# A wavelet convolution on one Trainium2 core: another order of the transposes, X's parts counted apart, and weight tiles issued between stores

## The edit

Five orders are changed.

- TensorE puts the transposes of ch+1 later: groups 0 and 1 after `own(ch, 2)` in place of after `own(ch, 0)`, groups 2 and 3 after `own(ch, 3)` in place of before it, groups 4 and 5 before `own(ch, 4)` in place of after it. Groups 0 and 1 use banks 1 and 0 where they used 0 and 1, and `haar_2` no longer waits for an evacuation of ch+1.
- ScalarE does `high_1` before the first normalisation, and all of `high_t` 0 to 3 after the third.
- VectorE takes four of the eight statistics pieces at the head of the period, before `low_1`; `low_t` 0 and 1 move behind `final(ch, 2)`, `low_t` 4 and 5 ahead of `final(ch, 4)`.
- Each quarter of an `X` slot has a semaphore of its own, and a piece of the statistics waits for its quarter alone.
- SyncE issues `TW0` at the period's head as before, `TW2` after the first store and `TW1` after the second store and the first load; before, all three came at the head.

The constant `LOAD` and the declaration of `x_in` change with it (`x_in = [[sem(f"x_in{s}{q}") for q in range(PARTS)] for s in range(SLOTS)]`).

```diff
@@ -174,7 +174,7 @@
         def pair(ch, v):
             return (UNITS * ch + v) % 2
 
-        S_OF = {"h1a": 0, "h1b": 1, "t0": 0, "t1": 1, "h2": 0, "t2": 1, "t3": 0, "t4": 1, "t5": 0, "t6": 1}
+        S_OF = {"h1a": 0, "h1b": 1, "h2": 0, "t0": 1, "t1": 0, "t2": 1, "t3": 0, "t4": 1, "t5": 0, "t6": 1}
 
         def s_bank(g):
             return S[S_OF[f"t{g}"]]
@@ -202,7 +202,7 @@
                 s = ch % SLOTS
 
                 wait(sp, stored[q], (ch - SLOTS + 1) * 16)
-                sp.dma_start(X[0:P, s, q * PART:(q + 1) * PART], plane(x, place, q)).then_inc(x_in[s], 16)
+                sp.dma_start(X[0:P, s, q * PART:(q + 1) * PART], plane(x, place, q)).then_inc(x_in[s][q], 16)
 
             def store_part(ch, q, place):
                 s = ch % SLOTS
@@ -213,28 +213,29 @@
                     wait(sp, xadd_done, at(PARTS, ch, q + 1))
                 sp.dma_start(plane(out, place, q), X[0:P, s, q * PART:(q + 1) * PART]).then_inc(stored[q], 16)
 
-            def load_tw(ch):
+            def load_tw0(ch):
                 b = ch % 2
-                place = [ch * n for n in TABLE]
-
 
                 wait(sp, o_done, at(UNITS, ch, -UNITS))
                 for r2 in range(4):
-                    src = bass.AP(table[0], place[0], [[PX, 32], [1, PX]])
+                    src = bass.AP(table[0], ch * TABLE[0], [[PX, 32], [1, PX]])
                     sp.dma_start(TW0[32 * r2:32 * r2 + 32, b, 2 * r2 * 48:2 * r2 * 48 + PX], src).then_inc(tw_in[b], 16)
 
-                def half_tile(tile, lv, half, row):
-
-                    n = PX + EDGE
-                    src = bass.AP(table[lv], place[1], [[PXE, 32], [EDGE, 2], [1, n]])
-                    sp.dma_start(tile[64 * half:64 * half + 64, b, row * 48:row * 48 + n], src).then_inc(tw_in[b], 16)
-
+            def half_tile(ch, tile, lv, half, row):
+
+                b, n = ch % 2, PX + EDGE
+                src = bass.AP(table[lv], ch * TABLE[lv], [[PXE, 32], [EDGE, 2], [1, n]])
+                sp.dma_start(tile[64 * half:64 * half + 64, b, row * 48:row * 48 + n], src).then_inc(tw_in[b], 16)
+
+            def load_tw1(ch):
+                wait(sp, l1_done, at(1, ch, -1))
+                for half in range(2):
+                    half_tile(ch, TW1, 1, half, 4 * half)
+
+            def load_tw2(ch):
                 wait(sp, l2_done, at(1, ch, -1))
                 for half in range(2):
-                    half_tile(TW2, 2, half, 0)
-                wait(sp, l1_done, at(1, ch, -1))
-                for half in range(2):
-                    half_tile(TW1, 1, half, 4 * half)
+                    half_tile(ch, TW2, 2, half, 0)
 
             sp.dma_start(WCf.rearrange("c (l n) -> c l n", l=LV),
                          wconv_w.rearrange("l (c s) a b -> c l (s a b)", s=4)).then_inc(weights_in, 16)
@@ -258,7 +259,9 @@
             sp.wait_ge(pads_clear, 4)
             for lv in range(LV):
                 sp.wait_ge(table_first[lv], 16)
-            load_tw(0)
+            load_tw0(0)
+            load_tw1(0)
+            load_tw2(0)
             for lv in range(LV):
                 sp.dma_start(table[lv].ap()[FIRST:C, :], PLACE[lv][FIRST:C, :]).then_inc(table_in[lv], 16)
 
@@ -272,13 +275,16 @@
                 if ch + 1 == FIRST:
                     for lv in range(LV):
                         sp.wait_ge(table_in[lv], 16)
-                if not past_end(ch + 1):
-                    load_tw(ch + 1)
+                more = not past_end(ch + 1)
                 store = ch > 0
                 load = store and not past_end(ch + 5)
                 out_place = x_place(ch - 1) if store else 0
                 in_place = x_place(ch + 5) if load else 0
                 for q in range(PARTS + 1):
+
+                    for turn, load_level in enumerate((load_tw0, load_tw2, load_tw1)):
+                        if more and q == turn:
+                            load_level(ch + 1)
                     if store and q < PARTS:
                         store_part(ch - 1, q, out_place)
                     if load and q > 0:
@@ -426,18 +432,15 @@
                 more = not past_end(ch + 1)
                 if ch > 0:
                     n1_out(ch - 1)
-                if more:
-                    normalise(ch + 1, 0)
                 for h in range(2):
                     high_1(ch, h)
                 if more:
+                    normalise(ch + 1, 0)
+                high_2(ch)
+                if more:
                     normalise(ch + 1, 1)
-                    for g in (0, 1):
-                        high_t(ch + 1, g)
-                high_2(ch)
-                if more:
                     normalise(ch + 1, 2)
-                    for g in (2, 3):
+                    for g in range(4):
                         high_t(ch + 1, g)
                 n2_out(ch)
                 if more:
@@ -499,8 +502,9 @@
                 op.then_inc(spread[lv], 1)
 
             def chan_stats(ch, c0, c1):
-                dve.wait_ge(x_in[ch % SLOTS], (ch // SLOTS + 1) * LOAD)
                 for c in range(c0, c1):
+
+                    dve.wait_ge(x_in[ch % SLOTS][c * PIECE // PART], (ch // SLOTS + 1) * 16)
                     op = nc.vector.bn_stats(ST[0:P, 8 * (ch % GC) + c, :], X[0:P, ch % SLOTS, c * PIECE:(c + 1) * PIECE])
                 return op
 
@@ -585,30 +589,29 @@
                 more = not past_end(ch + 1)
                 stats = ch > 0 and not past_end(ch + 4)
                 fresh = ch % GC == 1 and not past_end(ch + 2)
+                if stats:
+                    chan_stats(ch + 4, 0, 4)
                 for h in range(2):
                     low_1(ch, h)
                 final(ch, 0)
+                if stats:
+                    chan_stats(ch + 4, 4, 6)
+                low_2(ch)
+                final(ch, 1)
+                if stats:
+                    chan_stats(ch + 4, 6, 7)
+                final(ch, 2)
                 if more:
                     for g in (0, 1):
                         low_t(ch + 1, g).then_inc(t_low, 1)
                 if stats:
-                    chan_stats(ch + 4, 0, 2)
-                low_2(ch)
-                if stats:
-                    chan_stats(ch + 4, 2, 3)
-                final(ch, 1)
-                if stats:
-                    chan_stats(ch + 4, 3, 5)
-                final(ch, 2)
+                    last = chan_stats(ch + 4, 7, 8)
                 if more:
                     for g in (2, 3):
                         low_t(ch + 1, g).then_inc(t_low, 1)
-                if stats:
-                    last = chan_stats(ch + 4, 5, 8)
                 if fresh:
                     stats_mean(last, group_of(ch) + 1)
                 final(ch, 3)
-                final(ch, 4)
                 if more:
                     op = low_t(ch + 1, 4)
                     if fresh:
@@ -620,6 +623,8 @@
                     else:
                         op.then_inc(t_low, 1)
                     low_t(ch + 1, 5).then_inc(t_low, 1)
+                final(ch, 4)
+                if more:
                     op = low_t(ch + 1, 6)
                     if fresh:
                         take_var(group_of(ch) + 1).then_inc(var_ready, 1)
@@ -654,11 +659,9 @@
 
 
             def free_for_t(ch, g):
-                if g < 2:
-                    return h1_low, at(2, ch - 1, g + 1)
-                if g == 2:
-                    return t_low, at(NG, ch, 2)
-                if g == 3:
+                if g == 0:
+                    return h1_low, at(2, ch - 1, 2)
+                if g == 1:
                     return h2_low, at(1, ch - 1, 1)
                 return t_low, at(NG, ch, g - 1)
 
@@ -695,9 +698,8 @@
                     op.then_inc(h1_full, 1)
 
             def haar_2(ch):
+
                 wait(pe, h1_low, at(2, ch, 2))
-                if not past_end(ch + 1):
-                    wait(pe, t_low, at(NG, ch + 1, 1))
                 for part, t in enumerate((XH1, XL1)):
                     for c in range(4):
                         g = 4 * (c // 2) + c % 2
@@ -814,9 +816,6 @@
                 inner(ch, 0, begun[0])
                 haar_1(ch)
                 own(ch, 0, begun[0]).then_inc(o_done, 1)
-                if more:
-                    transposes(ch + 1, 0)
-                    transposes(ch + 1, 1)
                 wait(pe, fin, at(UNITS, ch, 0))
                 own(ch, 1, begun[1])
                 haar_2(ch)
@@ -827,10 +826,13 @@
                 inner(ch, 2, begun[2])
                 own(ch, 2, begun[2]).then_inc(o_done, 1)
                 if more:
+                    transposes(ch + 1, 0)
+                    transposes(ch + 1, 1)
+                wait(pe, fin, at(UNITS, ch, 2))
+                own(ch, 3, begun[3])
+                if more:
                     transposes(ch + 1, 2)
                     transposes(ch + 1, 3)
-                wait(pe, fin, at(UNITS, ch, 2))
-                own(ch, 3, begun[3])
                 outer(ch, 3, begun[3])
```

(13 more changed lines are left out.)

## The computation

```python
g = groupnorm(x, G=32)                      # no affine part
cur, coeffs = g, []
for i in range(3):                          # three Haar levels
    co = haar2d(cur)                        # 4 bands at half the size
    cur = co[:, :, 0]
    coeffs.append(dwconv5x5(co, wconv_w[i]) * wscale[i])
nxt = 0
for i in reversed(range(3)):
    coeffs[i][:, :, 0] += nxt
    nxt = ihaar2d(coeffs[i])
base = dwconv5x5(g, base_w) * base_scale + base_b
return x + base + nxt
```

## Baseline

| | |
|---|---|
| median of 3 runs | 1997.07 us (1996.16 to 2005.6) |
| profiled execution | 1987.04 us |
| span of its trace | 1985.3 us |
| TensorE matmul (PE) busy | 1816.1 us, 91% |
| VectorE (DVE) busy | 1469.2 us, 74% |
| ScalarE (ACT) busy | 971.7 us, 49% |
| GpSimd (POOL) busy | 961.4 us, 48% |
| granted TensorE clock, mean | 0.996 of full speed |
| queue 1 of the DMA | 63.1% of 16 engines' span |

### Its profile

One profiled execution on the slowest core, in us unless ns is written; L12 is line 12 of the kernel. 1 busy time (PEld: TensorE's weight loads), 2 busy tenths in 40 slices (PEclk: granted clock), 3 DMA queues, 4 the chain that ended last, 5 costly groups with the idle time before them and its releaser, 6 DMA issues.

```text
span 1985.3 us, 92774 instructions
## 1 busy us (share of the span) xinstructions
PE 1816.1 (91%) x41696; PEld 1655.2 (83%) x41696; DVE 1469.2 (74%) x2790; ACT 971.7 (49%) x1520; POOL 961.4 (48%) x966
## 2 busy tenths in 40 slices
PE   0589999999999999999999999999999999999997
PEld 0478888888888888888888888888888888888886
DVE  6278777877777777777777777777877787777764
ACT  6345545454545454545454545454554545454542
POOL 0045454554455454545454545454545454545554
PEclk9999999999999999999999999999999999999999
DMA  7856666666666666666666666666666666666643
GB/s 158 258 147 183 197 186 188 190 185 201 170 190 187 200 180 198 182 189 170 203 178 193 174 192 179 195 186 193 182 199 178 192 188 186 186 188 188 185 119 107
DMA packets 148217, 364.79 MB, mean 184 GB/s; under 512 B 24656, under 2 KB 61520, under 8 KB 147536
## 3 DMA queue, kind: packets, MB, share of 16 engines
q1 hardware_dynamic: 147824, 358.86, 63.1%
HBM read 194.56 MB, written 164.20 MB: 181 GB/s over the span
## 4 chain that ended last, share of the span: by engine, by line
PE 43%; issue 27%; POOL 21%; ACT 3%; DMA 2%; DVE 2%; SPq 0%; DVEq 0%; POOLq 0%
PE O L680 25%; POOL X L319 17%; PE A L680 9%; PE S L673 8%; POOL N L310 4%; DVE XL L552 1%; ACT XH L373 1%; ACT XN L391 1%; ACT EC L359 1%; PE S L706 1%; DMA table<-EC 1%; DMA table<-XHL 1%; DMA out<-X 1%; PE S L653 0%; PE S L693 0%
## 5 line engine op out<-in xcount | busy, mean ns | idle before, releaser
L680 PE MATMUL O<-TW,XHL 128*128 128x192 f16 (+3 forms) x24192 | 1163.3, 217 | 18.9 <-issue 11.6
L680 PEld LDWEIGHTS O<-TW,XHL 64*128 64x128 f16 (+1 forms) x24192 | 1007.9, 95 | 101.7 <-issue 77.1
L319 POOL TENSOR_TENSOR X<-X,N 112x448 f32<-112x448 f32 x762 | 763.8, 1042 | 7.5
L310 POOL TENSOR_TENSOR N<-N 112x448 f32<-112x448 f32 x192 | 194.1, 1032 | 947.4 <-ACT N L404 947.4
L568 DVE SCALAR_TENSOR_TENSOR X<-O,X 112x896 f32<-112x896 f32 (+2 forms) x480 | 478.2, 996 | 70.7 <-PE O L680 67.1
L367 ACT ACTIVATE XHL<-S 128x448 f16<-128x448 f32 x672 | 334.8, 542 | 398.5 <-PE S L673 299.7
L545 DVE TENSOR_TENSOR XHL<-S,XHL 128x448 f16<-128x448 f32 x672 | 394.6, 618 | 117.8 <-ACT XHL L367 114.8
L504 DVE BATCH_NORM_STATS2 ST<-X 112x6 f32<-112x448 f32 x768 | 437.2, 612 | 5.2 <-DMA X<-in_x 4.9
L673 PE MATMUL S<-ident,XN 112*128 112x112 f32 x2688 | 338.4, 264 | 88.9 <-DVE XL L552 56.0
L680 PE MATMUL A<-TW,XH 64*128 64x80 f16 (+5 forms) x8256 | 398.4, 198 | 4.8 <-issue 4.5
L391 ACT ACTIVATE XN<-X,NB,RG 112x1024 f32<-112x1024 f32 (+1 forms) x288 | 397.2, 1379 | 1.3 <-DVE SQ L540 1.3
(11 more groups left out here) (57 smaller groups left out, 298.1 us busy)
## 6 DMA issues: line engine op xcount, KB each, us to landing
X<-in_x SPq DMA_DIRECT2D x384, 392.0 KB
out<-X SPq DMA_DIRECT2D x384, 392.0 KB
TW<-table SPq DMA_DIRECT2D x384, 72.0 KB, 2.4
TW<-table SPq DMA_DIRECT2D x384, 30.0 KB, 3.1
table<-X SPq DMA_DIRECT2D x1, 2895.0 KB, 23.8
table<-EC SPq DMA_DIRECT2D x1, 2895.0 KB, 34.5
table<-XHL SPq DMA_DIRECT2D x1, 2400.0 KB, 14.2
table<-X SPq DMA_DIRECT2D x1, 579.0 KB, 15.8
```

The source lines that it names most:

```text
L310: op = nc.gpsimd.tensor_tensor(v, v, n, ALU.add)
L319: op = nc.gpsimd.tensor_tensor(v, v, n, ALU.add)
L680: op = nc.tensor.matmul(bank, lhs, rhs, start=not begun[0], stop=True, skip_group_check=True)
```

## On the chip

Change in run time: -3.8%.

The changed kernel takes 1924.79 us (median of 4 runs, 1907.04 to 1929.63) against 1996.62 us before: the ratio is 0.9615, with a 95% interval of 0.9545 to 0.9686. The profiled execution after took 1929.63 us, the slowest of its four; the one before, with 1987.04 us, was among the quicker ones of its kernel. The two traces therefore show 58.5 us of difference in span (1985.3 and 1926.8), not the 72 us of the medians.

A forecast was written before the change was run, and what follows sets the result against it. The prediction took TensorE, busy for 91% of the span, to set the pace. Its terms, 56 + 10 - 8 = 58 us of gain from 1996.62 us, gave 1939 us, range 1916 to 1976.

The forecast's parts named there:

- The wait is taken away: TensorE's first transposes no longer wait for the evacuation of `haar_1`: 56.0 us in 87 waits, all on the path.
- a pipeline that doesn't run dry: Group of eight transposes behind that wait, 0.99 us against about 0.8 late: some 0.1 us per period, 10 us over 96.
- 8 us of new short waits: Loss set for TensorE's transposes of groups 2 and 3, which want `low_t` 0 and 1, now behind `final(ch, 2)`.
- the sum of 58 us: Total gain forecast for the kernel: 56 + 10 - 8 = 58 us.
- SyncE's tiles between the stores: Four weight tiles fall between stores released about 2 us apart; needed only at the next period's head.
- the loads slip by 1 to 2 us: SyncE's loads come 1 to 2 us later, which the quarter semaphores were said to allow.
- The 3.01 us of the four tiles: SyncE's four weight tiles in a period, counted by the prediction as 3.01 us of transfer.
- The strongest way to the other side: Late loads hold VectorE's head statistics, `low_1` comes late, TensorE waits 0.8 us per period in `haar_2`: about 2008 us; slower 0.06.

## Afterwards

### Why the prediction was right, and where it was wrong

The forecast was 1939 us with a range of 1916 to 1976; the kernel went from 1996.62 to 1924.79 us. **The main cause is that TensorE no longer waits for `haar_1`'s evacuation (56.0 us in 87 waits before, none after), which shortens its undisturbed period, from one `haar_1` to the next where nothing else holds TensorE, from 19.27 to 18.23 us; and this counts only because SyncE, with its weight tiles between the stores, keeps up with the shorter period.** With TensorE's, ScalarE's and VectorE's new order but the tiles at the period's head the kernel took 1985.09 us; with SyncE's part and the quarter semaphores alone in the old kernel 1993.52 us. TensorE's, ScalarE's and VectorE's parts were not run apart. In the period shown after the change `low_1` ends 1.54 us before `haar_2` begins, more than the 1.23 us normalisation that ScalarE used to put ahead of it, so TensorE's order alone may have been enough: an estimate.

- *The wait is taken away, 56 us, and a pipeline that doesn't run dry gives 10 us more.* Right in mechanism, too small in size. From the start of `own` of block 0 to `haar_2`, the transposes left out, TensorE took 3.83 us before and 2.99 us after in undisturbed periods: 0.84 us, or 80 us over 95 periods, where 66 were counted.
- *Nothing else was counted as a gain.* A term was missing. The transposes of group 6 had been held up by the evacuation of group 4, by about 0.2 us in a plain period, and the change moved groups 4 and 5 ahead of a block of matmuls. With that move alone undone the undisturbed period grew by 0.15 us, and by 0.32 us in periods with statistics, which come every third time. The wait stands in no row of waits, since earlier matmuls were still draining. Plain periods gain 1.00 to 1.04 us in all, the 31 periods with statistics 1.21 us: about 103 us.
- *8 us of new short waits, for the evacuations that now sit behind `final` of block 2.* The waits feared are not there: the transposes of groups 2 and 3 wait for nothing. But 103 us became 58.5 us in the two traces, so some 45 us were given back, most of it to something the prediction did not know: blocks of instructions that reach TensorE late. Such waits grew from 20.6 to 45.5 us, and behind the six longest (2.04 to 3.74 us) the granted clock went from 2.4 to 1.2 GHz for 27.3 us in all, at most 13.6 us of loss; with 3.3 us more of waiting for weight tiles that is 42 of the 45. With X's loads thinned to 32 of 896 columns the late blocks fell to 7.2 us and the time to 1869.77 us. The gain was counted too small and the loss too small, and the two nearly cancelled: that the sum of 58 us is that of the traces is luck.
- *SyncE's tiles between the stores cost nothing and the loads slip by 1 to 2 us.* Right as far as it goes: the third load of a period goes out 1.3 us later and the fourth about 2, and VectorE waits for X only 16.2 us in all. What failed is that SyncE's part was taken as harmless and the whole gain put on TensorE's path. It is the condition for the gain: with the tiles at the head the time is 60 us longer. The 3.01 us of the four tiles are also no transfer; they are time in which SyncE is issuing, and issuing takes it about 12 us of every period. SyncE does its issues and its waits one after another, and with the tiles at the head and the statistics late it goes round in about 19.5 us. Less what it waits for GpSimd, which is its slack, the round is about 18.5 us in the kernel before (19.8 - 1.3) and 17.3 in the changed one (19.2 - 1.9), both estimates: the first fits a TensorE period of 19.3 us and not one of 18.2. In the changed kernel the tiles go out while SyncE would have waited for GpSimd or for a store to land; its waits for landings fell from 511.9 to 375.1 us (200 to 1800 us), shown here for the kernel before:

```profile
SPq L205 <- DMA out<-X: 511.9, 283, 4.8
SPq L214 <- POOL X L319: 106.6, 145, 1.9
```

- *The strongest way to the other side: late loads hold the statistics at VectorE's head and so `haar_2`.* It did not happen in the changed kernel (16.2 us of waits for X, none of `haar_2`). With the tiles at the head it did: 140.3 us of VectorE waiting for X, 20.9 us of `haar_2` waiting for `low_1`. With the statistics late in both orders of the tiles `haar_2` was free, and the tiles at the head still cost 1.7% of the old time (33 us) where they cost 3.1% (62 us) with the statistics at the head. So about half of the cost comes without statistics at the head, and up to half needs them; since the late blocks differ by 36 us between the two runs with the tiles at the head, the second half is not settled.

What stays open: why the late blocks sum up to 48.5 us in one order and 13.0 in another. In both orders of the tiles they fell when the statistics were moved back, from 45.5 to 20.9 and from 48.5 to 13.0 us, though that moves no transfer in the program. In the one run that thinned it, the load of data decided how late blocks come; no run shows which transfer holds which block.

### What to carry to other kernels

When the busiest engine's period is cut, ask of each other engine, the one that issues transfers above all, how long its own round is with its waits in it, and compare that with the new period: what left a microsecond of slack in the old period is a brake in the new one. Put issues that need nothing into the places where the issuing queue waits anyway. And read a structural gain from undisturbed periods and what is given back from the mean: the difference of the two says where to look next.

### What the runs showed of the hardware that was not expected

TensorE stops when its instructions come late: after the change, 40 waits over 0.15 us between 150 and 1870 us, 45.5 us in all, end 1.1 to 1.75 us behind the end of a 16 KB block of queue 8. All 40 fall on the same place of a block, the 193rd to 195th of 256 instructions when TensorE's are counted through, and so do those of the seven other traces. The profile books them as "issue", in the middle of a run of matmuls. To tell such a wait from others, count instructions. The longest of them, and what followed, in the timeline:

```profile
1593.48 0.20 PE L683 MATMUL A<-TW,XH 64*128 64x32 f16 x2 [3.74 <-issue]
...
1596.59 0.52 PE L683 MATMUL A<-TW,XH 128*128 128x96 f16 x4
...
1598.70 0.33 PE L683 MATMUL A<-TW,XH 128*128 128x96 f16 x4
```

Two stretches of it, during the wait and behind it; the last three figures are the granted clock, the share of the transfer engines and GB/s:

```profile
1589.00:1593.00 4.00, 0.74 (x39) 0.64 (x33) 1.00 (x1) 0.00 (x0) 0.00 (x0) 1.00 0.85 273
1593.50:1597.00 3.50, 3.50 (x38) 3.42 (x38) 1.72 (x3) 1.43 (x3) 0.00 (x0) 0.66 0.48 148
```

Four matmuls of the same shape take 0.52 us behind the wait and 0.33 us two microseconds later: the granted clock of the stretch behind it is 0.66. During the wait the transfer engines were 0.85 busy, against 0.69 from 200 to 1800 us. The Trainium skill's page "Runtime: NRT & Kernel Launch", section "Instruction fetch mechanics", says that instructions are refilled in 16 KiB blocks over a queue of the sequencer's own and that the cost of a block is mostly hidden. The trace agrees on the blocks (331 of 16 KB) and on most of them; 40 of them were not hidden, for 45.5 us. The same skill's page "DMA: Bandwidth & Descriptors", section "Issuing engines are not separate DMA queues", says that DMAs started by ScalarE, SyncE or GpSimd all run on the same 16 engines and interleave. It does not speak of instruction blocks; that late blocks fell to 7.2 us when SyncE's loads of X were thinned suggests that blocks share a path with them, and no run shows which.
